# Mixing phase of a transformer tower: scores without the masked quarter, one whole turn of the image, value products from three weight tiles

**Trace summary.** How to read it: one execution, slowest core, us unless ns; L and a number is a source line. 1 busy time by engine, 2 the same in 40 slices (tenths; PEclk the granted TensorE clock), 3 DMA queues, 4 the chain that set the end, 5 groups by cost and what they waited for, 6 DMA issues and landing times. The chain is left out here.

```text
span 1090.7 us, 21455 instructions
## 1 busy us (share of the span) xinstructions
PE 1003.3 (92%) x7940; PEld 844.7 (77%) x7940; DVE 847.3 (78%) x2313; ACT 596.9 (55%) x1794; POOL 358.8 (33%) x280
## 2 busy tenths in 40 slices
PE   1499999999999999999995899997899999879998
PEld 1368778777777777787774789997788888779998
DVE  7688888888888888887788876683677777478884
ACT  1456556556556466465452556553555666455654
POOL 2364464565555554444324212211111111011110
PEclk9699999999999999999997899998899999989999
DMA  7965546446446454000001800000100000000000
GB/s 174 221 121 113 97 78 117 90 85 116 83 92 116 74 101 87 1 1 1 1 1 10 239 2 1 2 5 18 52 2 3 2 3 2 2 8 23 29 31 29
DMA packets 25298, 60.92 MB, mean 56 GB/s; under 512 B 3446, under 2 KB 16363, under 8 KB 24812
## 3 DMA queue, kind: packets, MB, share of 16 engines
q0 software_dynamic: 7056, 38.54, 18.5%
q1 hardware_dynamic: 18140, 21.02, 7.9%
HBM read 56.11 MB, written 3.15 MB: 54 GB/s over the span
## 5 line engine op out<-in xcount | busy, mean ns | idle before, releaser
L637 PE MATMUL ring<-w,xs 128*128 128x512 f32 (+1 forms) x640 | 165.9, 381 | 1.0 <-DVE xs L359 0.6
L516 ACT ACTIVATE probs<-s_ps,nmax 128x128 f32<-128x128 f32 x384 | 140.9, 430 | 7.9 <-DVE nmax L371 7.9
L637 PEld LDWEIGHTS ring<-w,xs 128*128 128x128 f32 x640 | 113.0, 191 | 29.2 <-DVE xs L359 7.2
L643 PE MATMUL o_ps<-g,probs_t 128*128 128x192 f32 x768 | 132.8, 330 | 0.9 <-ACT probs_t L510 0.9
L510 ACT ACTIVATE probs_t<-ring 128x512 f32<-128x512 f32 x96 | 50.6, 598 | 147.2 <-PE ring L626 147.2
L643 PEld LDWEIGHTS o_ps<-g,probs_t 128*128 128x128 f32 x768 | 126.8, 193 | 1.3 <-issue 1.3
L1193 PE MATMUL hid_ps_f<-xs_f,w 128*128 128x256 f32 x768 | 121.5, 290 | 6.2 <-DVE xs_f L948 6.2
L1112 ACT ACTIVATE gf_f<-hid_ps_f,b 128x256 f32<-128x256 f32 x192 | 79.7, 466 | 82.3 <-PE hid_ps_f L1195 81.9
L1193 PEld LDWEIGHTS hid_ps_f<-xs_f,w 128*128 128x128 f32 x768 | 108.0, 195 | 6.8 <-issue 3.8
L254 POOL TENSOR_TENSOR rstd<-mv,nhalf 128x1 f32<-128x1 f32 x32 | 55.4, 1732 | 172.6 <-DVE mv L324 172.6
L268 POOL TENSOR_TENSOR probs<-probs,rinv 128x1536 f32<-128x1536 f32 x32 | 88.1, 2753 | 52.2 <-DVE rinv L379 52.2
(11 more groups left out here) (190 smaller groups left out, 2156.2 us busy)
## 6 DMA issues: line engine op xcount, KB each, us to landing
wte_acc<-in_wte POOLq DMA_DIRECT2D x49, 768.0 KB, 9.7
cls_a<-in_a SPq DMA_DIRECT2D x10, 576.0 KB, 10.1
out<-h SPq DMA_DIRECT2D x16, 192.0 KB, 2.0
x_pad<-in_x SPq DMA_DIRECT2D x2, 1152.0 KB, 31.1
raw<-in_ffn_w SPq DMA_DIRECT2D x4, 384.0 KB, 7.3
g<-in_w_o SPq DMA_DIRECT2D x1, 1152.0 KB, 9.9
g<-in_w_o SPq DMA_DIRECT2D x2, 576.0 KB, 14.4
probs<-in_w_o SPq DMA_DIRECT2D x1, 1152.0 KB, 21.7
```

The costliest lines, as they stand in the source:

```text
L516: ins = nc.scalar.activation(probs[:, q, i, :], s_ps[:, j, L * (i % HG):L * (i % HG) + L], ACT.Exp, bias=nmax[:, q, i:i + 1], scale=-1.0, ...
L637: nc.tensor.matmul(ring[b][:, 0:hi - lo], stack[i], w5[:, i, lo:hi], start=(i == 0), stop=False)
L643: ins = nc.tensor.matmul(o_ps[:, 0:D], probs_t[:, j, :], g[q][:, D * j:D * j + D], start=(j == 0), stop=(j == H - 1))
```

**Timings so far.**

| what | value |
|---|---|
| time, median of 3 runs | 1090.9 us (1088.76 to 1092.34) |
| profiled execution: its own time | 1092.5 us |
| profiled execution: span | 1090.7 us |
| granted TensorE clock, mean | 0.972 |
| TensorE busy | 1003.3 us (92%) |
| VectorE busy | 847.3 us (78%) |
| ScalarE busy | 596.9 us (55%) |
| GpSimd busy | 358.8 us (33%) |
| mixing phase | from the start to about 575 us |

**Task.**

```
xn = _layernorm(x, ln_w)
avg_wte = jnp.mean(wte, axis=0)
Q = xn[:, None, :, :] * W_qk[None, :, None, :]
attn = jnp.einsum('bhse,bhte->bhst', Q, Q) / math.sqrt(eb)
attn = jnp.where(causal[None, None], attn, -jnp.inf)
attn = jax.nn.softmax(attn, axis=-1)
Vv = xn[:, None, :, :] - avg_wte[None, None, None, :]
out = jnp.einsum('bhst,bhte->bhse', attn, Vv)
out = out * N_reg[None, None, :, None]
out = out.transpose(0, 2, 1, 3).reshape(xb, sb, H * eb)
out = out @ W_o.T
```

**Modification.** The normalised image is turned once, as float32, in two transposes into one bank: channels 0 to 127, and channels 64 to 191 reached by storing channels 128 to 191 twice. ScalarE copies the bank to `xt` and, rounded, to `xs_hi`; VectorE subtracts `xs_hi` from the bank and gets `xs_lo`. The split before the turn and the copy of the stacks are gone, and `ring[0]` no longer serves the turn.

The weights become three tiles: high part of rows 0 to 127, low part of the same, and one tile with the high part of rows 128 to 191 in its upper half and their low part in its lower half. A column group is still five matmuls.

The scores of the early 64 queries against the late 64 keys, which the mask removes, are left out. Each bank is formed by four matmuls of 64 queries (instead of one of 128), and so is each second half over 64 channels. In the third and fourth head of each bank the early and the late queries change places in the output rows, so that the mask and the counts have a second form, and attend uses two matmuls of 64 queries for these heads.

```diff
             def low_part(k, q):
-                dve.wait_ge(xn_hi, 2 * k + 2)
-                nc.vector.scalar_tensor_tensor(xn[q][:, D:2 * D], hc[:, q], rstd2[:, q:q + 1], f32(xn[q][:, 0:D]),
-                                               ALU.mult, ALU.subtract).then_inc(xn_lo, 1)
-                nc.vector.scalar_tensor_tensor(twice(xn[q], 1), hc[:, q, None, L:D].to_broadcast([L, 2, 64]),
-                                               rstd2[:, q:q + 1], f32(twice(xn[q], 0)), ALU.mult,
-                                               ALU.subtract).then_inc(xn_lo, 1)
-
-            def take_xs(k, q):
-                dve.wait_ge(xs_in_bank, k + 1)
-                nc.vector.tensor_copy(xs[q][:].rearrange("p a b -> p (a b)"), ring[0][:, 0:3 * L]).then_inc(bank_free[0], 1)
+                dve.wait_ge(xs_hi_ready, k + 1)
+                nc.vector.tensor_tensor(xs_lo[q][:].rearrange("p c l -> p (c l)"), o_ps[:, 0:2 * L],
+                                        f32(xs_hi[q][:]).rearrange("p c l -> p (c l)"), ALU.subtract).then_inc(xs_lo_ready, 1)
...
-                    take_xs(k + 1, 1 - q)
+                    low_part(k + 1, 1 - q)
...
-                if ahead2:
-                    low_part(k + 2, q)
...
             def take_xt(k, q):
                 act.wait_ge(xt_in_bank, k + 1)
                 nc.scalar.activation(xt[q][:].rearrange("p c l -> p (c l)"), o_ps[:, 0:2 * L],
                                      ACT.Copy).then_inc(xt_ready, 1)
+                nc.scalar.activation(xs_hi[q][:].rearrange("p c l -> p (c l)"), o_ps[:, 0:2 * L],
+                                     ACT.Copy).then_inc(xs_hi_ready, 1)
...
-            for i in range(3):
-                nc.scalar.activation(w5[:, i, :], raw[i], ACT.Copy).then_inc(w_hi, 1)
+            nc.scalar.activation(w3[:, HI, :], raw[0], ACT.Copy).then_inc(w_hi, 1)
+            nc.scalar.activation(w3[:, ENDS, :], raw[1], ACT.Copy).then_inc(w_hi, 1)
...
-            def transpose_xn(k, q, used, back2):
-                pe.wait_ge(xn_lo, 2 * k + 2)
-                wait_bank(0, used)
-                for i in range(3):
-                    ins = nc.tensor.transpose(ring[0][:, L * i:L * i + L].bitcast(F32R), xn[q][:, L * i:L * i + L],
-                                              identr[:])
-                ins.then_inc(xs_in_bank, 1)
+            def transpose_xn(k, q, back2):
+                pe.wait_ge(xn_ready, 2 * k + 2)
                 if back2:
                     pe.wait_ge(h_added, k - 2)
                 for c in range(2):
-                    for part in range(2):
-                        at = (D, L)[c] * part + (0, 2 * D)[c]
-                        ins = nc.tensor.matmul(o_ps[:, L * c:L * c + L], xn[q][:, at:at + L], identr[:],
-                                               start=(c == 0 and part == 0), stop=(c == 1 and part == 1),
-                                               skip_group_check=True)
+                    ins = nc.tensor.transpose(o_ps[:, L * c:L * c + L], xn[q][:, L * c:L * c + L], ident[:])
                 ins.then_inc(xt_in_bank, 1)
 
+            HALF = ((0, 0), (64, 0), (0, HG))
+            LATE, EARLY = slice(64, 128), slice(0, 64)
+
+            def score_block(j, part, x, y, start):
+
+                rows, queries, lo, keys = ((EARLY, LATE, 2, L), (LATE, LATE, 0, L), (EARLY, EARLY, 0, 64),
+                                           (LATE, EARLY, 2, 64))[part]
+                dst = s_ps[rows, j, :].rearrange("p (h l) -> p h l", h=HG)
+                return nc.tensor.matmul(dst[:, lo:lo + 2, 0:keys], x[:, queries], y[:, lo:lo + 2, 0:keys], start=start,
+                                        stop=not start, skip_group_check=True)
+
             def scores(k, q):
...
-                    nc.tensor.matmul(s_ps[:, j, :], xt[q][:, 0, :],
-                                     ys[:, HG * j:HG * j + HG, :].rearrange("p h l -> p (h l)"), start=True, stop=False)
-                for j, (at, lo) in enumerate(((0, 0), (64, 0), (0, HG))):
-                    nc.tensor.matmul(s_ps[:, j, :], xt[q][at:at + 64, 1, :],
-                                     ys_half[at:at + 64, lo:lo + HG, :].rearrange("p h l -> p (h l)"), start=False,
-                                     stop=True).then_inc(s_ready, 1)
+                    for part in range(4):
+                        score_block(j, part, xt[q][:, 0, :], ys[:, HG * j:HG * j + HG, :], True)
+                for banks in ((0, 1), (2,)):
+                    for part in range(4):
+                        for j in banks:
+                            at, lo = HALF[j]
+                            ins = score_block(j, part, xt[q][at:at + 64, 1, :], ys_half[at:at + 64, lo:lo + HG, :], False)
+                            if part == 3:
+                                ins.then_inc(s_ready, 1)
...
             def attend(k, q):
-                for j in range(H):
-                    ins = nc.tensor.matmul(o_ps[:, 0:D], probs_t[:, j, :], g[q][:, D * j:D * j + D], start=(j == 0),
-                                           stop=(j == H - 1))
+                for j in (0, 1, 4, 5, 8, 9):
+                    nc.tensor.matmul(o_ps[:, 0:D], probs_t[:, j, :], g[q][:, D * j:D * j + D], start=(j == 0),
+                                     stop=False, skip_group_check=True)
+                for j in (2, 3, 6, 7, 10, 11):
+                    for rows, queries in ((EARLY, LATE), (LATE, EARLY)):
+                        ins = nc.tensor.matmul(o_ps[rows, 0:D], probs_t[:, j, queries], g[q][:, D * j:D * j + D],
+                                               start=False, stop=(j == H - 1), skip_group_check=True)
                 ins.then_inc(pv_ready, 1)
...
                     if ahead1:
-                        pe.wait_ge(xt_ready, k + 2)
+                        pe.wait_ge(xs_lo_ready, k + 2)
```

More of the change, by code:

```diff
@@ L74, in mixing_phase @@
         wte_acc = sb("wte_acc", [L, NACC, WR * D])
-        w5 = sb("w5", [L, 5, GW], F32R)
+        w3 = sb("w3", [L, 3, GW], F32R)
         x_pad = sb("x_pad", [DC, 2, B, LP])
@@ L86, in mixing_phase @@
         wqk = sb("wqk", [L, 2, H])
-        nreg = sb("nreg", [L, 1])
-        mask = sb("mask", [L, L])
+        nreg = sb("nreg", [L, H])
+        mask = sb("mask", [L, 2, L])
         conv = [sb(f"conv{g}", [DC + 1, 2, QUAD, L]) for g in range(2)]
@@ L97, in mixing_phase @@
         hc = sb("hc", [L, 2, D])
-        xn = [sb(f"xn{q}", [L, 2 * D + 2 * L], F32R) for q in range(2)]
-        xs = [sb(f"xs{q}", [L, 3, L], F32R) for q in range(2)]
+        xn = [sb(f"xn{q}", [L, 2 * L]) for q in range(2)]
+        xs_hi = [sb(f"xs_hi{q}", [L, 2, L], F32R) for q in range(2)]
+        xs_lo = [sb(f"xs_lo{q}", [L, 2, L], F32R) for q in range(2)]
         xt = [sb(f"xt{q}", [L, 2, L]) for q in range(2)]
@@ L113, in mixing_phase @@
         nneg = sb("nneg", [L, 1])
-        wo_sum = sb("wo_sum", [L, 4, D])
+        wo_sum = sb("wo_sum", [L, 3, D])
         wte_sum, fix = ypre, ytmp
@@ L133, in mixing_phase @@
         halo_set = sem("halo_set")
+        s_cleared = sem("s_cleared")
         identr_ready = sem("identr_ready")
@@ L137, in mixing_phase @@
         w_lo = sem("w_lo")
-        w_pad = sem("w_pad")
         tap0_ready = sem("tap0_ready")
@@ L150, in mixing_phase @@
         hc_ready = sem("hc_ready")
-        xn_hi = sem("xn_hi")
-        xn_lo = sem("xn_lo")
-        xs_in_bank = sem("xs_in_bank")
+        xn_ready = sem("xn_ready")
         xt_in_bank = sem("xt_in_bank")
-        xs_ready = sem("xs_ready")
+        xs_hi_ready = sem("xs_hi_ready")
+        xs_lo_ready = sem("xs_lo_ready")
         xt_ready = sem("xt_ready")
@@ L185, in mixing_phase @@
         wte_v = io["wte"][0:WPIECE * L * WR, :].rearrange("(n p r) d -> n p (r d)", p=L, r=WR)
-        WO_ROWS = ([(0, 128, 0)], [(128, 192, 0), (0, 64, 64)], [(64, 192, 0)])
-        raw = [g[0][:, :], g[1][:, :], probs[:].rearrange("p a h l -> p (a h l)")[:, 0:GW]]
+        WO_ROWS = ([(0, 128, 0)], [(128, 192, 0), (128, 192, 64)])
+        WO_LOADS = 3
+        raw = [g[0][:, :], g[1][:, :]]
         POOL_IMAGES = 16
@@ L191, in mixing_phase @@
         FIRST_LOADS = 11
-        def twice(x, part):
-            return x[:, 2 * D + L * part:2 * D + L * part + L].rearrange("p (a d) -> p a d", a=2)
         def conv_done(k):
@@ L213, in mixing_phase @@
         G_COLS = [(j * BANK, min((j + 1) * BANK, GW)) for j in range(5)]
+        HI, LO, ENDS = 0, 1, 2
         @block.sync
@@ L289, in _ @@
             rstd_2(1, 1)
-            pool.wait_ge(w_in, 16 * 4)
+            pool.wait_ge(w_in, 16 * WO_LOADS)
             for n in range(NACC):
                 pool.dma_start(wte_acc[:, n], wte_v[n]).then_inc(wte_in[n], 16)
-            pool.wait_ge(w_hi, 2)
-            nc.gpsimd.tensor_tensor(w5[0:64, 4, :], raw[1][0:64], f32(w5[0:64, 1, :]), ALU.subtract).then_inc(w_lo, 1)
             for k in range(B):
@@ L370, in row_max @@
                     head = s_ps[:, j, L * i:L * i + L]
```

(137 more changed lines are left out.)

**After the run.** Faster: a run takes 3.4% less time than it did.

| | before | after |
|---|---|---|
| time, median | 1090.47 us (4 runs) | 1054.48 us (4 runs, 1051.25 to 1055.29) |
| ratio, 95% interval | | 0.9664, 0.9638 to 0.969 |
| profiled execution, own time / span | 1092.5 / 1090.7 us | 1051.25 / 1049.5 us |
| TensorE busy | 1003.3 us | 960.4 us |
| VectorE busy | 847.3 us | 807.1 us |

The change took 36.0 us off the medians. The two profiled executions differ by 41.2 us, as the one of after is the fastest of its four; stages are compared in them.

The account below looks back on a forecast made before the run. The prediction took the longer of TensorE's and VectorE's loops, each about 16.5 us per image, to set the mixing's pace. Savings of 18 (images with convolution), 8 (last images) and 8 (start) sum to 34 us: 1057 us, range 1038 to 1074.

Parts of the forecast that it names:

- TensorE's work per image: Mixing phase: from about 16.5 us to about 15.2 us, with 0.5 off the turn, 1.0 off scores, 0.2 added for attend.
- The premise: Scores in the mixing: the two 64-query halves run side by side, streaming 384 columns instead of 512 per pair of halves.
- VectorE's loop: Mixing phase, images with convolution: the loop falls by about 0.7 us, from about 16.5 to 15.8 us.
- the 2.64 us low part: VectorE in the mixing: it goes, but the convolution behind it should be held by GpSimd's 2.75 us normalise in its stead.
- the short low part and the smaller copy: VectorE in the mixing: the only work its loop loses, about 0.7 us per image.
- the images with convolution: Mixing phase, 25 or so images ruled by VectorE: 25 x 0.7 = 18 us less.
- the last images: Mixing phase, last six images, which follow TensorE: 6 x 1.25 = 8 us less.
- The start: Kernel start: 7 to 8 us less, with 1.15 MB of weight load and a 2.1 us copy gone, a second VectorE subtraction added.
- The forecast's way to a slower kernel: Scores and attend: if 64-column halves do not overlap, over 3 us more per image, about 1170 us; chance of slower 0.06.

**Why the prediction held, and where its terms were off.**

**What made the kernel faster.** The mixing was paced by two loops that were nearly equally long: TensorE's own work, 16.5 us per image, and VectorE's chain through GpSimd and ScalarE, 16.55 us while there was convolution. The change shortened both, and only so did the distance between images fall from 16.56 to 15.56 us, 27.2 of the 41.2 us between the two profiled executions; another 9.8 us came from a shorter start. That both were needed is shown by each half alone: with only the cut scores the kernel took 1085.5 us, 5.9 less than before, TensorE waited 14.4 us in 22 waits for VectorE, and images came every 16.47 us; with only the new turn, tiles and start it took 1080.8 us, 10.7 less, and images came every 16.49 us. Together: 36.0 us, from 1090.5 to 1054.5. From the scores of image 1 to those of image 31 the cut scores alone saved 5.7 us and the new turn alone 1.6, both together 27.2; most of the 10.7 us is the shorter start (9.5 us).

**TensorE's work per image.** The prediction took 16.5 us down to 15.2: 0.5 us for the turn, 1.0 for the scores, 0.2 back for attend. The scores fell by 1.07 us (4.58 to 3.51), attend grew by 0.14 us, and with nearly all of TensorE's waits gone (ScalarE emptying the first column group earlier, VectorE taking the first row maxima ahead of the first convolution) images came every 15.17 us. The premise was that matmuls of 64 queries into separate halves of the output rows run side by side. Three banks of scores over 128 channels stream 3 x 768 x 2 = 4608 columns; at the rate of the unsplit ones (2.67 us for 6 x 512, 0.87 ns a column) one after another they would take 4.0 us, and they took 2.05. The Trainium skill, "TensorE: Matmul & The Clock Gate", section "Why this matters for your kernels", says that matmuls of few output rows run at the same time when each output starts in its own group of 32 partitions. The trace agrees for halves of 64: 4.0 / 2.05, about 1.95 times.

**VectorE's loop.** The prediction said that the 2.64 us low part would bring almost nothing, because it ended with GpSimd's 2.75 us normalise and the convolution would be held in its place. So it was: the first convolution took 3.19 us where the same operation took 0.74 us elsewhere. Between 60 and 450 us all 24 first convolutions that met the normalise ended 0.54 to 0.55 us behind it, whether they began 0.10 or 0.95 us into it. Row maxima, which read one tensor in PSUM and one in SBUF, were not held: moved ahead of that convolution (with the first column group emptied early) they began while the normalise ran and took 0.30 to 0.33 us each, and the kernel fell by 10.1 us, to 1041.8. The Trainium skill, "SBUF — State Buffer", section "SBUF: two separate sides", says that the ports which GpSimd shares with VectorE are an exclusive lock: of a GpSimd operation that reads SBUF and a VectorE operation with two SBUF inputs, the one that starts first keeps them for its whole length. The trace agrees in the main: the normalise began at 332.41 us and ended at 335.16, the convolution began at 332.51 and ended at 335.70. The 0.54 us behind the normalise are 0.20 less than the operation takes by itself, so that a small part of it seems to have been done before.

Off was the size: 0.7 us were forecast for the loop (to 15.8 us) and about 1.05 us came, from 16.54 us (the same operation at 340.03 and 356.57 us before) to 15.49 us (330.08 to 345.57 after). The two terms that the forecast named, the short low part and the smaller copy, are 0.26 and 0.13 us by their start times, 0.39 us together, so the 0.7 does not follow from them. The rest came from what it did not name: the 0.27 us addition to `h`, which had stood behind the low part, now ran ahead of the hold; the end of the low part and the convolution had taken 0.80 us behind the normalise, and the held convolution takes 0.47; and a product ahead of the normalise became 0.06 us shorter.

**Which loop rules.** The prediction gave the images with convolution to VectorE and the last ones to TensorE at 15.2 us. It missed a wait of TensorE: the fourth column group of the value products needs the bank of the first, and ScalarE emptied it 0.4 us too late. ScalarE now also writes `xs_hi` (0.26 us) ahead of four exponentials, and TensorE, with a shorter turn, reaches that group 0.56 us sooner behind the turning of the probabilities (5.75 us without the wait, 6.31 before), so that most of what the turn saved went into the wait. With it TensorE's path stood at 15.56 us: the last images gained 0.92 us each, not 1.25, and in the images with convolution that path, not VectorE's loop of 15.49 us, was the longer one, by a hair. Emptying that bank earlier brought only 2.6 us (the intervals overlap; the distance between images fell from 15.56 to 15.50 us), since VectorE's loop then ruled; with the maxima moved as well, 12.7 us in all.

**The start.** Forecast were 7 to 8 us, and 9.8 came by the scores of image 1 (57.72 to 47.94 us), so this term was too small. The load of the third weight tile was most of it: with that load back in place and waited for, its data unused, the first row maxima came 6.5 us later again, of 9.65, and the scores of image 1 9.0 us later, of 9.8, as GpSimd's root stood behind another load that was late too. In the medians that kernel was slower by only 4.4 us, 1058.9 instead of 1054.5, and the intervals overlap. What the split of image 1 and one copy less are worth by themselves was not isolated.

**The sum.** Forecast: 18 (images with convolution) + 8 (last images) + 8 (start) = 34 us, 1057 us. By the profiled executions: 27.2 for the images, of which the last five distances account for 4.3 (the very last had been only 16.20 us) and the rest for 22.9, and 9.8 for the start, 37.0 in all; the medians fell by 36.0. That 1054.5 us came out so near is partly luck: the last images were set nearly 4 us too high, the others and the start 5 and 2 us too low. In the images with convolution two errors met: VectorE's loop was forecast 0.3 us too long and TensorE's path 0.4 us too short. The forecast's way to a slower kernel, halves that do not overlap, did not occur. The tail's 4.2 us are not attributed: the granted clock there differed, 0.78 against 0.89, and the same stretch took 39.8 us in the kernel with the third load back and 41.9 us in the one with the first group emptied early, against 38.5 after and 42.7 before.

**What to carry to other kernels.**

When one engine is never idle and another never waits for it, measure both loops: a saving on one alone shows almost nothing (5.7 us and 1.6 us alone in the stretch that the loops pace, 27.2 together), and each half tried by itself would look hardly worth keeping. Look at what an operation that you remove was waiting for, because its successor may inherit the wait, as the convolution did here; if the next operation cannot be held, put it first. After a cut, list the new waits at once: this one left 0.4 us per image for a bank, and 12.7 us lay in the order of two kinds of statement, of which the first alone brought 2.6 us and the second was not tried alone.

**What the runs showed of the hardware.**

- A VectorE operation with two SBUF tensors that met GpSimd's 2.75 us multiplication did not run slowly but stood until it ended: 3.19 us or 2.34 us for 0.74 us of work, as it began 0.10 or 0.95 us into it, and both ended 0.54 to 0.55 us behind it. The maxima, with one operand in PSUM, began while such a multiplication ran and kept their 0.30 to 0.33 us.
- Float32 matmuls of 64 queries (64 output rows, columns of the array) ran in pairs at almost no loss: 24 instructions of 256 and 128 columns in 2.05 us with 128 rows, and with quarters of the array (64 rows, 64 columns) 24 in 1.46 us, where the unsplit form took 1.91 us for 6 of 512.
